# Spreading batch words by a TensorE product and comparing them from PSUM, in a routed feed-forward kernel

### Which function is being tuned?

```python
B, S, H, E = 32, 512, 512, 8
# x, ctx: (32, 512, 512) f32; w: (1024,); gate_w: (8, 512); expert_w: (8, 512, 512)
ln  = layernorm(x)                                   # over the last axis
x1  = x + ((ln @ w[512:])[:, :, None] + (ctx @ w[:512])[:, None, :] + bias)
ln1 = layernorm(x1)
chosen = argmax(ln1 @ gate_w.T, axis=-1)             # one expert of 8 per token
out = x1 + ln1 + ln1 @ expert_w[chosen].T           # the chosen expert's 512x512 matrix
```

### What was edited?

The batch words of a token tile (one f32 word for each token, on its partition) go to TensorE as the first operand of a product with the identity, read as bf16 (the upper half of the word) and broadcast by a stride of zero over 128 columns. The product has the batch of token c in column c on all partitions. VectorE compares it, from PSUM, with a constant that holds the batch of each row, and writes `ohT` itself. The VectorE operation of slots 1 and 5 of eight (SQUARE + 1) goes, and the new one is put in slots 3 and 7 (SQUARE + 3); TensorE's part stays in slots 2 and 6; ScalarE's copy goes.

```diff
-        "batch_of_col": np.where(c < 3 * B, c % B, -1)[None],
+        "batch_of_row": np.where(p < 3 * B, p % B, -1),
...
-        ps_ohT = ps_rows[:, 0:4 * P // 2].bitcast(BF16).rearrange("p (t c) -> p t c", c=P)
+        ps_batches = ps_rows[:, :].rearrange("p (t c) -> p t c", c=P)
...
-            def copy_ohT(k):                                  # ScalarE
-                act.wait_ge(oh_T, k + 1)
-                if k >= 2:
-                    act.wait_ge(enc_bcast, 4 * (k - 2) + 4)
-                h = k % 2
-                nc.scalar.activation(ohT[:, 4 * h:4 * h + 4, :], ps_ohT[:, :, :], ACT.Copy)\
-                  .then_inc(oh_T_copied, 1)
...
-            def transpose_onehot(k):                          # TensorE
-                pe.wait_ge(oh_set, k + 1)
+            def spread_batches(k):
+                for n in range(4 * k, 4 * k + 4):
+                    pe.wait_ge(meta_in[n // TS % 2][n % TS], 16 * (n // (2 * TS) + 1))
                 if k > 0:
-                    pe.wait_ge(oh_T_copied, k)
+                    pe.wait_ge(oh_T_set, k)
...
                 for j in range(4):
-                    last = nc.tensor.transpose(ps_ohT[:, j, :], oh[:, j, :], ident_b[:, :])
-                last.then_inc(oh_T, 1)
+                    batch = meta[:, 4 * k + j, W_BATCH:W_BATCH + 1].bitcast(BF16)[:, 1:2]
+                    last = nc.tensor.matmul(ps_batches[:, j, :], batch.to_broadcast([P, P]), ident_b[:, :],
+                                            start=True, stop=True)
+                last.then_inc(batches_spread, 1)
...
             def onehot_batches(k):                            # VectorE
-                for j in range(4):
-                    n = 4 * k + j
-                    dve.wait_ge(meta_in[n // TS % 2][n % TS], 16 * (n // (2 * TS) + 1))
-                if k > 0:
-                    dve.wait_ge(oh_T, k)
-                tt(oh[:, :, :], batch_of_col_b[:, :].unsqueeze(1).to_broadcast([P, 4, P]),
-                   meta[:, 4 * k:4 * k + 4, W_BATCH:W_BATCH + 1].bitcast(FP32).to_broadcast([P, 4, P]),
-                   ALU.is_equal).then_inc(oh_set, 1)
+                dve.wait_ge(batches_spread, k + 1)
+                if k >= 2:
+                    dve.wait_ge(enc_bcast, 4 * (k - 2) + 4)
+                h = k % 2
+                ts(ohT[:, 4 * h:4 * h + 4, :], ps_batches[:, :, :], table("batch_of_row"), None, ALU.is_equal)\
+                    .then_inc(oh_T_set, 1)
...
-                for offset, work in ((SQUARE + 1, onehot_batches), (SQUARE + 3, variances), (SQUARE + 4, x_deltas)):
+                for offset, work in ((SQUARE + 3, onehot_batches), (SQUARE + 3, variances), (SQUARE + 4, x_deltas)):
```

More of the change, by code:

```diff
@@ L120, in build @@
         before_b = sb("before_b", [P, P], BF16)
-        batch_of_col_b = sb("batch_of_col_b", [P, P], BF16)
         ones_b = sb("ones_b", [P, P], BF16)
@@ L196, in build @@
         meta = sb("meta", [P, NG * TS, WORDS], I32)
-        oh = sb("oh", [P, TS // 2, P], BF16)
         ohT = sb("ohT", [P, TS, P], BF16)
@@ L279, in build @@
         deltas = sem("deltas")
-        oh_set = sem("oh_set")
-        oh_T = sem("oh_T")
-        oh_T_copied = sem("oh_T_copied")
+        batches_spread = sem("batches_spread")
+        oh_T_set = sem("oh_T_set")
         enc_bcast = sem("enc_bcast")
@@ L431, in _ @@
             act.wait_ge(const_in, 16)
-            for dst, name in ((ident_b, "ident"), (before_b, "before"), (batch_of_col_b, "batch_of_col")):
+            for dst, name in ((ident_b, "ident"), (before_b, "before")):
                 nc.scalar.activation(dst[:, :], table(name), ACT.Copy).then_inc(tables_set, 1)
-            act.wait_ge(tables_set, 4)
+            act.wait_ge(tables_set, 3)
             def load_ctx(m):
@@ L516, in slot @@
                     normalise(u - NORM)
-                k = half_at(u, SQUARE + 3)
-                if k is not None:
-                    copy_ohT(k)
                 for e in weights_at(u, W_BATCH_E + 3):
@@ L546, in _ @@
             pe.wait_ge(heads_in, 48)
-            pe.wait_ge(tables_set, 4)
+            pe.wait_ge(tables_set, 3)
             for c in range(HC):
@@ L603, in enc_to_rows @@
                 if halves > 0:
-                    pe.wait_ge(oh_T_copied, halves)
+                    pe.wait_ge(oh_T_set, halves)
                 if s > 0:
@@ L643, in transpose_onehot @@
                 for j in range(4):
-                    last = nc.tensor.transpose(ps_ohT[:, j, :], oh[:, j, :], ident_b[:, :])
-                last.then_inc(oh_T, 1)
+                    batch = meta[:, 4 * k + j, W_BATCH:W_BATCH + 1].bitcast(BF16)[:, 1:2]
+                    last = nc.tensor.matmul(ps_batches[:, j, :], batch.to_broadcast([P, P]), ident_b[:, :],
+                                            start=True, stop=True)
+                last.then_inc(batches_spread, 1)
             def spread_enc(n):
                 if n % 4 == 0:
-                    pe.wait_ge(oh_T_copied, n // 4 + 1)
+                    pe.wait_ge(oh_T_set, n // 4 + 1)
                 if n > 0:
@@ L703, in slot @@
                 if k is not None:
-                    transpose_onehot(k)
+                    spread_batches(k)
                 s = step_at(u, 4)
@@ L747, in _ @@
             cp(counts[:, :], table("queue_start")).then_inc(tables_set, 1)
-            dve.wait_ge(tables_set, 4)
+            dve.wait_ge(tables_set, 3)
             dve.wait_ge(g_summed, 1)
```

### Where does the old version spend its time?

One profiled execution on the slowest core, in us unless ns is written; L12 is line 12 of the kernel. 1 busy time (PEld: TensorE's weight loads), 2 busy tenths in 40 slices (PEclk: granted clock), 3 DMA queues, 4 the chain that ended last, 5 costly groups with the idle time before them and its releaser, 6 DMA issues.

```text
span 686.0 us, 14443 instructions
## 1 busy us (share of the span) xinstructions
PE 568.5 (83%) x3809; PEld 290.7 (42%) x3870; DVE 471.4 (69%) x1438; ACT 341.6 (50%) x671; POOL 420.8 (61%) x404
## 2 busy tenths in 40 slices
PE   4422444999899989898999999999989989999994
PEld 2111112554444445354445454444444545555552
DVE  4126964877586868586768686868678967787662
ACT  1046634555364645454545555555545655676650
POOL 4042575767567676667566677676747777567432
PEclk9975556999999999999999999999999999999998
DMA  8999367695958686676768585967533555343110
GB/s 310 418 393 359 123 232 239 172 316 163 328 160 272 223 262 228 211 259 219 275 185 310 178 310 162 323 178 259 164 131 102 155 125 186 115 153 111 73 78 12
DMA packets 59114, 145.29 MB, mean 212 GB/s; under 512 B 32796, under 2 KB 33180, under 8 KB 49824
## 3 DMA queue, kind: packets, MB, share of 16 engines
q0 software_dynamic: 25776, 67.54, 30.0%
q10 hardware_dynamic: 8352, 60.82, 26.0%
q1 hardware_dynamic: 24912, 16.01, 7.5%
HBM read 112.42 MB, written 35.83 MB: 216 GB/s over the span
## 4 chain that ended last, share of the span: by engine, by line
POOL 27%; DMA 24%; issue 19%; PE 17%; DVE 7%; SPq 3%; ACT 0%; POOLq 0%; DVEq 0%; ACTq 0%
POOL queue L392 13%; PE ps_mm L682 13%; DMA out<-res,meta 9%; POOL xb L402 7%; DMA meta<-queue 7%; POOL out L408 6%; DMA w_all<-in_w_T 6%; DVE w_all L797 2%; PE ps_lnT L661 2%; DMA queue<-payload,entry 2%; SPq L351 1%; DMA xb<-in_x,meta 1%; DVE res L1034 1%; PE ps_bcast L653 1%; DVE xb L1020 1%
## 5 line engine op out<-in xcount | busy, mean ns | idle before, releaser
L682 PE MATMUL ps_mm<-w_all,hiT 128*128 x1080 | 325.7, 383 | 1.1
L505 ACT ACTIVATE hiT<-ps_lnT 128x512 f16<-128x512 f32 x135 | 80.6, 597 | 255.9 <-PE ps_lnT L661 255.9
L682 PE MATMUL ps_mm<-w_all,loT 128*128 x540 | 206.2, 382 | 0.0
L392 POOL DMA_INDIRECT queue<-payload,entry x128 | 130.8, 1022 | 118.9 <-DVE payload L914 84.7
L1034 DVE SCALAR_TENSOR_TENSOR res<-ps_mm,pick_scale,xb 128x512 f32<-128x512 f32 x135 | 101.2, 750 | 133.6 <-PE ps_mm L682 80.2
L402 POOL DMA_INDIRECT xb<-in_x,meta x136 | 145.6, 1071 | 73.0 <-issue 38.9
L408 POOL DMA_INDIRECT out<-res,meta x135 | 137.3, 1017 | 65.0 <-issue 35.9
L682 PEld LDWEIGHTS ps_mm<-w_all,hiT 128*128 128x128 f16 x1080 | 100.8, 98 | 123.5 <-issue 23.8
L497 ACT ACTIVATE ln<-xb,ln_bias,rstd 128x512 f32<-128x512 f32 x135 | 108.4, 803 | 0.0
L475 ACT ACTIVATE junk<-xb,meta 128x512 bf16<-128x512 f32 x136 | 97.0, 713 | 18.7 <-DMA xb<-in_x,meta 18.7
L1020 DVE SCALAR_TENSOR_TENSOR xb<-xb,delta,ps_bcast 128x512 f32<-128x512 f32 x136 | 100.4, 738 | 2.2 <-PE ps_bcast L653 1.7
(11 more groups left out here) (113 smaller groups left out, 428.3 us busy)
## 6 DMA issues: line engine op xcount, KB each, us to landing
c_in<-in_ctxT ACTq DMA_DIRECT2D x29, 1024.0 KB, 6.0
x_in<-in_xT ACTq DMA_DIRECT2D x29, 1024.0 KB, 8.9
w_all<-in_w_T SPq DMA_DIRECT2D x8, 1024.0 KB, 38.7
c_in<-in_ctxT SPq DMA_DIRECT2D x3, 1024.0 KB, 14.0
x_in<-in_xT SPq DMA_DIRECT2D x3, 1024.0 KB, 16.9
meta<-queue SPq DMA_DIRECT2D x136, 3.0 KB, 6.9
xb<-in_x,meta POOLq DMA_INDIRECT x136
out<-res,meta POOLq DMA_INDIRECT x135
```

The source lines that it names most:

```text
L392: pool.indirect_dma_start(queue, bass.IndirectOffsetOnAxis(ap=entry[:, j:j + 1], axis=0), payload[:, s * TS + j, :], None, bounds_check=en ...
L505: nc.scalar.activation(hiT[:, n % 2, :], ps_lnT[:, :], ACT.Copy).then_inc(hi_set, 1)
L682: last = nc.tensor.matmul(ps_mm[:, n % 2, :], lhs[:, n % 2, xs], w[:, bass.ds(e, 1), here].rearrange("p a h -> p (a h)"), start=(k == 0), ...
```

### What were the times without the change?

| | us |
|---|---|
| time, median of 3 runs (lowest, highest) | 686.99 (686.88, 690.2) |
| the profiled execution, its own time | 687.8 |
| its span | 686.0 |
| TensorE busy | 568.5 (83%) |
| VectorE busy | 471.4 (69%) |
| GpSimd busy | 420.8 (61%) |
| ScalarE busy | 341.6 (50%) |

### Did it help?

The kernel now needs 0.75% more time.

The kernel after takes 692.17 us, the median of 20 runs (686.7 to 697.99), against 686.99 us (685.48 to 696.84). The ratio is 1.0075, with a 95% interval of 1.0051 to 1.01. It is slower, by about 5 us. The profiled executions are closer than the medians: 687.8 us before and 689.88 us after. They show the mechanism, and 2 of the 5 us.

What follows compares the result with a forecast made beforehand. The prediction took TensorE to bound the kernel from about 125 us on. From 687.0 us it took 8.1 to 9 us, gave back some 2 to 3 us in other waits of VectorE and the scatters, and forecast 681 us, range 675 to 688.

Steps and rivals of the forecast that it cites:

- The kernel is bound by TensorE, and its idle time is what is left to win: From about 125 us on: TensorE busy for some 93%, two products taking 532 of 686 us; its idle time could be won.
- Removing 8.1 us of waits for the one-hot saves them: Between 125 and 590 us, TensorE's 13 waits of 0.62 us each, directly ahead of the slot's twelve products, would go.
- GpSimd should not take the gain back: GpSimd waits 84.7 us for VectorE's payloads; these would come earlier when the slot ahead of the ranking is shorter.
- The comparison takes about 683 ns from PSUM: VectorE's 34 new comparisons, judged by a 512-wide operation at 683 ns, replace 34 x 689 ns; its sum about equal.
- It fits into slots 3 and 7: VectorE's comparison should fit into slots 3 and 7 of eight, where the engine sat idle for 0.98 and 1.18 us.
- The rival for slower, a dear load of 128 identical columns: TensorE's stride-zero loads cost some 100 ns more each, 14 us less the 8 us: 693 us; slower by over 0.5% 0.10.
- The start may give about 1 us: Near 96 us, a 5.5 us wait for the one-hot hangs on data arriving and may give about 1 us.

### Why was the prediction wrong?

It forecast 681 us (675 to 688) and faster; the time was 692.17 us against 686.99 us. The main cause: the waits that the change removed were not on the path that sets the pace, so they came back as longer waits of TensorE in another place, and after those its clock more often fell to half while the path hung on it, for 1.6 us each time. Below, a step is the work on eight tiles, in slots numbered 0 to 7, and `loT` is what VectorE computes from the bank of PSUM that TensorE writes next.

- **"The kernel is bound by TensorE, and its idle time is what is left to win": wrong, and the step from which the rest follows.** TensorE is busy for 93%, but the length of a step of eight tiles is set by a ring: payload from VectorE, 17 us of back-to-back indirect DMAs on GpSimd, mostly 7 to 8.7 us until the scatter has landed and one of four result buffers is free, 10.1 us or 11.7 us of VectorE and TensorE until the next payload. The test: with six result buffers the kernel before took 660.17 us against 682.15 us timed beside it, a ratio of 0.9683, and TensorE's busy share rose to 98%.
- **"Removing 8.1 us of waits for the one-hot saves them": the waits went, the time didn't.** The forecast put them in slot 2, behind the table addition and ahead of the ranking. The regular ones lie in slot 6. In the trace before, the transposes of a slot 2 and of a slot 6 in the step after it are

```profile
396.68 0.40 PE L644 MATMUL ps_rows<-ident_b,oh 128*128 128x128 bf16 x4
...
447.38 0.40 PE L644 MATMUL ps_rows<-ident_b,oh 128*128 128x128 bf16 x4 [0.61 <-DVE oh L1011]
```

The first started without such a wait; the waits of 0.6 us come some 9 us after each payload (here the payload of 438.04 us). There GpSimd is at its enqueues and TensorE has slack. So TensorE came earlier to slot 2 and waited there for `loT` instead: 26.1 us against 17.9 us. With six result buffers in both kernels the same change gives 654.72 us against 660.17 us: the saving is real where TensorE does set the pace.
- **Left out of the sum: what a longer single wait does to the clock. By the runs this is where most of the 5 us come from.** Idle time that was in two places of a step, 0.6 us in one and mostly 1.0 to 2.3 us in the other, came together in waits of up to 2.8 us. After some of them the granted clock was at 1.2 GHz, and the part of the ring from the result of slot 1 to the payload took 11.7 us in place of 10.1 us: twice in ten steps of the trace before, four times in that after. Three runs bear it out. With only the one-hot's waits taken out of the kernel before, by a later call of the transposes, the time was 1.0069 (1.0023 to 1.0115) of before, and the mean granted clock 0.920 against 0.933; that of the kernel after is 0.921. With twelve unused products per step in TensorE's idle time the changed kernel was at 1.0009 (0.9967 to 1.0051) and its clock at 0.931. The same products in the kernel before left it at 1.0005 (0.997 to 1.004). The mean clocks hold the start of the kernel too, where a lower clock cost hardly any time: up to 120 us it is 0.72 in the trace before and 0.67 in that after, and the payload at its end comes at 120.03 and 120.36 us. So the times carry the argument, and the mean clocks only go with it. How the 5 us divide among single stretches isn't shown: either kernel has a trace of one execution, and these two differ by 2 us.
- **"GpSimd should not take the gain back": wrong.** Its wait for payloads was read as slack that earlier payloads would shorten. The payloads can't come earlier: they are on the same ring, behind its own scatter. The wait before the enqueues fell from 84.7 us to 71.5 us, and the payload that came at 472.60 us before comes at 475.80 us after.
- **"The comparison takes about 683 ns from PSUM": close,** 747 ns, 2 us more than the old one-hot in all. The Trainium skill, "VectorE: DVE Perf Modes", section "Why PSUM operands drop a tier", has fp32 operands from PSUM at the base rate; the trace agrees as far as it goes, the operation being no faster than the 683 ns of the `loT` operation with a PSUM input; no run here has the same comparison on SBUF.
- **"It fits into slots 3 and 7": right for the time.** It brought a new wait, ScalarE's square root for the variances (1.1 us before, 38.4 us after), which looks like a culprit. With the variances put first the kernel was still slower than before, 1.0053 (1.0016 to 1.009), and with six buffers the changed kernel carries 32.4 us of it from 125 to 590 us and is the fastest of all.
- **The rival for slower, a dear load of 128 identical columns, was wrong:** most of these loads took 98 ns, as for a packed tile, and the products took 14.1 us. The time did come out on the slower side, but not by this cause.
- **"The start may give about 1 us": it gave nothing.** The payload that came at 120.03 us before comes at 120.36 us after.

### What carries over to other kernels?

A busy share of 93% doesn't say that the engine sets the pace: follow one period of the pipeline around, from a fixed event to the same event of the next step, and ask of a wait whether it lies on that ring; here a steady 17 us on GpSimd in every step gave it away. Before taking away a wait off the ring, look at where the idle time will gather, since one long pause of TensorE can cost more than two short ones, as the moved call showed here (1.0069). The first thing to change was the number of result buffers: 3.2% for 4 KB per partition, and this change then paid too.

### What did the runs show of the hardware?

- The granted clock fell to 1.2 GHz in stretches within a phase in which TensorE is over 90% busy. Waits of 2.24 us (before) and 2.82 us (after) were followed by one, waits of 2.34 us (before) and 1.97 us (after) were not, and each fall of the clock on the ring cost some 1.6 us. The length of a wait doesn't decide it: one of 1.66 us (before) was followed by a stretch too. Filling part of the pause with 0.8 us of useless products, from 143 us on, brought the mean clock of the changed kernel from 0.921 to 0.931.
- A scatter of 128 rows of 2 KB by indirect DMA mostly took 7.0 to 8.7 us from its start on GpSimd to the operation that reuses its buffer, while loads and other indirect DMAs were under way. The Trainium skill, "DMA: Bandwidth & Descriptors", section "Anatomy of one DMA — SWDGE (gpsimd) path", gives about 2.0 us of fixed cost and the bytes at 436 GB/s on top, which for these 256 KB makes an estimate from that page of 2.6 us. The measured time here is about three times that, and the measured one decides for this kernel.
- A first operand broadcast by a stride of zero, taken as bf16 from the upper half of f32 words, was loaded by TensorE in 98 ns, as a packed one is.
